# A state-space decoder layer: prologue and tail reordered, two preparations moved to GpSimd, eight factor places

### What is the reference?

```python
def mamba(x, W_dbc, b_dbc, W_dt, b_dt, A_log, D):          # x: (16, 128, 512), 16 states
    A = -exp(A_log)
    deltaBC = x @ W_dbc.T + b_dbc                           # 128 + 16 + 16 columns
    lo, B, C = split(deltaBC, [128, 144])
    delta = softplus(lo @ W_dt.T + b_dt)
    h = associative_scan(exp(delta[..., None] * A), delta[..., None] * B[:, :, None, :] * x[..., None], axis=1)
    return einsum('blds,bls->bld', h, C) + D * x

def cross(x, ctx, mask):
    s = where(mask[:, None, :], einsum('bsd,bmd->bsm', x, ctx) / sqrt(512), -1e30)
    return where(any(mask)[:, None, None], softmax(s) @ ctx, 0)

def ffn(x, factors, bias):                                  # 8 factors of 512 x 512
    return einsum('btd,rde->bte', x, factors) / sqrt(8) + bias

x = layernorm(x + mamba(x, ...))
x = layernorm(x + cross(x, ctx, mask))
x = layernorm(x + ffn(x, factors, bias))
```

### What was edited?

The selection rows (which spread a bias row over its chunk's channels) no longer come by a transfer and a VectorE cast; GpSimd copies them from the identity. The three bfloat16 parts of the feed-forward bias are made by GpSimd ahead of the units; VectorE made them after unit 6. The factor blocks have eight places in SBUF for four, are added from unit 4 at 46 units for 32 blocks (from unit 3 at 42). Two transfers move from ScalarE's queue to SyncE's, the mask's moves forward. The C rows lie in the order step quarter, tile, state, so that a load of several tiles reads one block. 38 idle matmuls stand for 30. In the prologue the second tile's C transpose comes ahead of the first tile's delta transpose, and the mask's expansion ahead of the first softplus end. The tables of the first and the last tiles change.

```diff
-RF = 4
+RF = 8
-WARM = 30
+WARM = 38
-PROJECT = dict(lo=12, copy_lo=13, ct=13, copy_ct=13, z0=16, z1=17, store_ct=17, scale_x=15, sp_abs=18, sp_exp=18,
+PROJECT = dict(lo=12, copy_lo=13, ct=13, copy_ct=14, z0=16, z1=17, store_ct=17, scale_x=14, sp_abs=18, sp_exp=18,
...
-    2: dict(lo=1, copy_lo=2, ct=3, copy_ct=2, z0=4, z1=5, store_ct=4, scale_x=2, sp_abs=4, sp_exp=6, sp_ln=6,
-            softplus_end=7, dT=8, delta_x=8, load_xT=-1, load_x=0),
+    2: dict(lo=1, copy_lo=2, ct=3, copy_ct=2, z0=5, z1=5, store_ct=4, scale_x=0, sp_abs=4, sp_exp=5, sp_ln=6,
+            softplus_end=7, dT=9, delta_x=8, load_xT=-2, load_x=0),
...
-    4: dict(lo=20, copy_lo=21, ct=23, copy_ct=23, z0=26, z1=27, store_ct=26, scale_x=23, sp_abs=27, sp_exp=28,
+    4: dict(lo=20, copy_lo=21, ct=23, copy_ct=23, z0=26, z1=27, store_ct=27, scale_x=23, sp_abs=27, sp_exp=28,
...
-              store_out=25, load_ctxT=9, load_ctx=13)
+              store_out=23, load_ctxT=9, load_ctx=13)
 LATE = {
-    13: dict(z2_mean=12, rstd1=12, z2_shift=14, x2_norm=15, x2T=17, x2T_copy=17, ffn0=18, max=7, rstd0=0,
-            x1_norm=3, x1T=5, x1T_copy=5, scores=6, probs=7, ffn1=20, ffn2=21, ffn3=22, z3_stats=22, z3_mean=23,
-            store_out=27),
-    14: dict(z3_mean=23, probs=9, x1T=6, store_out=23, rstd1=14, pT_copy=12),
-    15: dict(ffn1=21, ffn2=21, pn=9, readout=13, rstd2=24, rstd0=0, x2T_copy=19, probs=9, rv=9, pT=11, pT_copy=11,
-            z2_stats=12, z2_mean=13, rstd1=13, z2_shift=15, x2_norm=17),
+    13: dict(z2_mean=12, rstd1=12, z2_shift=14, x2_norm=15, x2T=18, x2T_copy=18, ffn0=19, max=7, rstd0=0,
+            x1_norm=3, x1T=5, x1T_copy=5, scores=6, probs=7, ffn1=21, ffn2=23, ffn3=23, z3_stats=24, z3_mean=25,
+            store_out=28, rstd2=24, z3_norm=26),
+    14: dict(z3_mean=23, probs=9, x1T=6, store_out=24, rstd1=14, pT_copy=12),
+    15: dict(ffn1=20, ffn2=20, pn=9, readout=13, rstd2=24, rstd0=0, x2T_copy=18, probs=9, rv=9, pT=11, pT_copy=11,
+            z2_stats=11, z2_mean=13, rstd1=12, z2_shift=14, x2_norm=16, x2T=15, ffn0=17, x1_norm=2, ffn3=20, max=7),
 }
-FACTORS = (3, 42)
+FACTORS = (4, 46)
...
-        fac_in = [flat(delta_sb[:, n, 8:12, :]) for n in range(RF)]
+        fac_in = [flat(delta_sb[:, n % C, 8 + 4 * (n // C):12 + 4 * (n // C), :]) for n in range(RF)]
...
-                sp.dma_start(cT[t, :, :], ct_sb[:, :]).then_inc(ct_stored, 16)
+                sp.dma_start(cT[:, t, :, :], ct_sb[:, :]).then_inc(ct_stored, 16)
...
-                src = cT[first:first + n, s:s + Q, :].rearrange("(o j) s n -> o j (s n)", o=1)
+                src = cT[i % IT, first:first + n, :, :].rearrange("(o j) s n -> o j (s n)", o=1)
...
             load_xT(0)
+            sp.dma_start(raw_sb, bias_rows).then_inc(biases_in, 16)
+            sp.dma_start(ident_sb[:, :], ident).then_inc(ident_in, 16)
             sp.dma_start(A_sb[:, :, :], A_log).then_inc(alog_in, 16)
             load_xT(1)
             load_x(0)
             load_x(1)
+            sp.dma_start(mask_sb[:, :], mask).then_inc(mask_in, 16)
             load_xT(2)
-            sp.dma_start(mask_sb[:, :], mask).then_inc(mask_in, 16)
...
+            def select_chunks():
+
+                pool.wait_ge(ident_in, 16)
+                for part in range(PARTS):
+                    rows = slice(32 * part, 32 * part + 32)
+                    ones = ident_sb[rows, 32 * part:32 * part + C].rearrange("p (c a) -> p c a", a=1)
+                    nc.gpsimd.tensor_copy(in_chunks(sel_sb[rows, :]), ones.to_broadcast((32, C, P))).then_inc(sel_ready, 1)
+
+            def split_ffn_bias():
+
+                for part in range(PARTS):
+                    v = ffn_raw if part == 0 else ffn_rest
+                    nc.gpsimd.tensor_copy(ffn_part_sb[:, :], v).then_inc(ffn_step, 1)
+                    pool.wait_ge(ffn_step, 2 * part + 1)
+                    rows = slice(32 * part, 32 * part + 32)
+                    nc.gpsimd.tensor_copy(ffn_bias_sb[rows, :], ffn_part_sb[rows, :]).then_inc(ffn_bias_ready, 1)
+                    pool.wait_ge(ffn_bias_ready, part + 1)
+                    if part < PARTS - 1:
+                        nc.gpsimd.tensor_tensor(ffn_rest, v, ffn_part_sb[:, :], ALU.subtract).then_inc(ffn_step, 1)
+                        pool.wait_ge(ffn_step, 2 * part + 2)
...
+            select_chunks()
+
+            pool.wait_ge(sel_ready, PARTS)
             pool.wait_ge(D1_ready, 1)
             scale_x(0)
             scale_x(1)
+            pool.wait_ge(xd_ready, 2)
+            pool.wait_ge(ffn_bias_in, 16)
+            split_ffn_bias()
...
             proj_ct(0)
             proj_lo(1)
             proj_bc(1)
+            proj_ct(1)
             proj_dT(0)
             proj_z(1, range(C))
-            proj_ct(1)
...
             dve.wait_ge(biases_in, 16)
-            split(raw_sb, rest_sb, biases_sb, NB, 0)
-            dve.wait_ge(sel_in, 16)
-            nc.vector.tensor_copy(sel_sb[:, :], sel_raw).then_inc(sel_ready, 1)
+            split_biases()
...
             copy_ct(0)
+            expand_mask()
             softplus_end(0)
...
-                if k == 3:
-                    expand_mask()
-                if k == 6:
-                    dve.wait_ge(ffn_bias_in, 16)
-                    split(ffn_raw, ffn_rest, ffn_bias_sb, D, 1)
...
-    cT = nc.dram_tensor("c_spread", (NT, S, P), F32, kind="Internal").ap()
+    cT = nc.dram_tensor("c_spread", (IT, NT, Q, P), F32, kind="Internal").ap()
```

More of the change, by code:

```diff
@@ L134, in at_least, with decoder_layer @@
         eng.wait_ge(sem, value)
-def decoder_layer(nc, x, xT, ctx, ctxT, mask, WdbcT, b_lo, bias_rows, ffn_bias_rows, WdtT, A_log, Dv, factors, ident, sel_rows,
+def decoder_layer(nc, x, xT, ctx, ctxT, mask, WdbcT, b_lo, bias_rows, ffn_bias_rows, WdtT, A_log, Dv, factors, ident,
                   cT, out):
@@ L166, in decoder_layer @@
         ffn_bias_sb = sb("ffn_bias_sb", KB, D, dt=BF16)
-        ones_sb = sb("ones_sb", KB, P, dt=BF16)
+        ones_sb = sb("ones_sb", P, P, dt=BF16)
         mhalf_sb = sb("mhalf_sb", P, 1)
@@ L204, in decoder_layer @@
         rv_sb = sb("rv_sb", P, NT)
-        raw_sb, rest_sb, sel_raw = prod_sb[0:KB, 3, 0, 0:NB], prod_sb[0:KB, 3, 1, 0:NB], prod_sb[0:KB, 4, 0, :]
+        raw_sb, rest_sb = prod_sb[0:KB, 3, 0, 0:NB], prod_sb[0:KB, 3, 1, 0:NB]
         ffn_raw, ffn_rest = C_sb[0:KB, 1, 2, :], C_sb[0:KB, 1, 3, :]
-        part_sb = sb("part_sb", KB, D, dt=BF16)
+        part_sb = sb("part_sb", KB, NB, dt=BF16)
+        ffn_part_sb = sb("ffn_part_sb", KB, D, dt=BF16)
         mask_sb = sb("mask_sb", 1, NT * P, dt=U8)
-        fac_in = [flat(delta_sb[:, n, 8:12, :]) for n in range(RF)]
+        fac_in = [flat(delta_sb[:, n % C, 8 + 4 * (n // C):12 + 4 * (n // C), :]) for n in range(RF)]
         bx_ps = ps("bx_ps", P, 2, W)
@@ L240, in bc_bank @@
             return y_ps[:, 1 + t, :] if t < 2 else pj_ps[:, :]
-        Wdbc_in, Wdt_in, blo_in, ident_in, Dv_in, alog_in, mask_in, biases_in, ffn_bias_in, sel_in = map(
-            sem, ("Wdbc_in", "Wdt_in", "blo_in", "ident_in", "Dv_in", "alog_in", "mask_in", "biases_in", "ffn_bias_in",
-                  "sel_in"))
+        Wdbc_in, Wdt_in, blo_in, ident_in, Dv_in, alog_in, mask_in, biases_in, ffn_bias_in = map(
+            sem, ("Wdbc_in", "Wdt_in", "blo_in", "ident_in", "Dv_in", "alog_in", "mask_in", "biases_in", "ffn_bias_in"))
         xT_loaded, x_loaded, C_loaded = sems("xT_loaded", RX), sems("x_loaded", 2), sems("C_loaded", 2)
@@ L247, in decoder_layer @@
         ct_stored, out_stored = sem("ct_stored"), sems("out_stored", 2)
-        zeroed, A_exp, A_ready, D1_ready, neg_ready, ones_ready, mhalf_ready, sel_ready, bias_step, biases_ready, first_ready, bc_ready = map(
+        zeroed, A_exp, A_ready, D1_ready, neg_ready, ones_ready, mhalf_ready, sel_ready, bias_step, biases_ready, first_ready, bc_ready, ffn_step, ffn_bias_ready = map(
             sem, ("zeroed", "A_exp", "A_ready", "D1_ready", "neg_ready", "ones_ready", "mhalf_ready", "sel_ready",
-                  "bias_step", "biases_ready", "first_ready", "bc_ready"))
+                  "bias_step", "biases_ready", "first_ready", "bc_ready", "ffn_step", "ffn_bias_ready"))
         fac_added, fsum_copied, F_ready = map(sem, ("fac_added", "fsum_copied", "F_ready"))
@@ L281, in store_ct @@
                 sp.wait_ge(ct_copied, t + 1)
-                sp.dma_start(cT[t, :, :], ct_sb[:, :]).then_inc(ct_stored, 16)
+                sp.dma_start(cT[:, t, :, :], ct_sb[:, :]).then_inc(ct_stored, 16)
             def load_C(i):
                 first, n = lanes(i)[0], len(lanes(i))
-                s = Q * (i % IT)
                 sp.wait_ge(ct_stored, 16 * (lanes(i)[-1] + 1))
@@ L354, in _ @@
         def _(pool):
-            nc.gpsimd.memset(ones_sb[:, :], 1.0).then_inc(ones_ready, 1)
             nc.gpsimd.memset(mhalf_sb[:, :], -0.5).then_inc(mhalf_ready, 1)
@@ L397, in _ @@
             nc.scalar.preload_act_table_set("natural_log_exp_and_others")
[L398 to L401, removed]
```

(32 more changed lines are left out.)

### What does the profiler show before the change?

One profiled execution on the slowest core, in us unless ns is written; L12 is line 12 of the kernel. 1 busy time (PEld: TensorE's weight loads), 2 busy tenths in 40 slices (PEclk: granted clock), 3 DMA queues, 4 the chain that ended last, 5 costly groups with the idle time before them and its releaser, 6 DMA issues.

```text
span 502.3 us, 8909 instructions
## 1 busy us (share of the span) xinstructions
PE 458.0 (91%) x3294; PEld 385.8 (77%) x3294; DVE 415.1 (83%) x601; ACT 394.5 (79%) x742; POOL 364.9 (73%) x330
## 2 busy tenths in 40 slices
PE   8875979798999999999999999999999999989785
PEld 7775979797878787878787888878787777877552
DVE  2769767689898989898998989898989999997533
ACT  2757867798989898989989898989898978785211
POOL 0353849589787879697888878787879798979201
PEclk9977979899999999999999999999999999999789
DMA  6174456645161514251432325151523222220201
GB/s 196 48 249 137 137 163 147 199 118 110 36 134 44 127 65 125 64 119 52 93 96 66 104 72 120 44 146 44 127 64 85 65 64 63 65 85 0 85 21 42
DMA packets 26381, 47.99 MB, mean 96 GB/s; under 512 B 2881, under 2 KB 3361, under 8 KB 26338
## 3 DMA queue, kind: packets, MB, share of 16 engines
q1 hardware_dynamic: 25394, 46.51, 34.0%
q10 hardware_dynamic: 944, 0.92, 0.6%
HBM read 43.09 MB, written 4.33 MB: 94 GB/s over the span
## 4 chain that ended last, share of the span: by engine, by line
PE 59%; DVE 25%; DMA 8%; issue 4%; ACT 2%; POOL 1%; ACTq 0%; SPq 0%; POOLq 0%; DVEq 0%
DVE h_sb L864 17%; PE y_ps L538 13%; PE bx_ps L538 13%; PE at_ps L679 8%; PE at_ps L538 4%; DMA delta_sb<-in_factors 3%; PE pj_ps L538 3%; PE pj_ps L646 3%; PE pj_ps L548 3%; PE pj_ps L571 2%; PE pj_ps L554 2%; DMA xT_in<-in_xT 2%; DVE st_sb L799 2%; PE at_ps L663 2%; DMA prod_sb<-in_sel_rows 2%
## 5 line engine op out<-in xcount | busy, mean ns | idle before, releaser
L388 POOL TENSOR_TENSOR h_sb<-h_sb,C_sb 128x512 f32<-128x512 f32 x256 | 321.6, 1277 | 61.0 <-DVE h_sb L864 60.2
L864 DVE TENSOR_TENSOR_SCAN h_sb<-a_sb,bx_ps 128x512 f32<-128x512 f32 x256 | 304.3, 1208 | 26.1 <-PE bx_ps L538 21.6
L434 ACT ACTIVATE a_sb<-delta_sb,A_sb 128x508 f32<-128x508 f32 (+3 forms) x304 | 189.2, 642 | 2.6 <-DVE h_sb L864 2.6
L538 PE MATMUL bx_ps<-ident_sb,prod_sb 128*128 128x128 f32 x1024 | 159.6, 279 | 12.9 <-DVE h_sb L864 11.5
L448 ACT ACTIVATE prod_sb<-dx_sb,BC_sb 128x512 f32<-128x512 f32 x240 | 170.4, 713 | 0.7 <-PE bx_ps L538 0.7
L538 PEld LDWEIGHTS bx_ps<-ident_sb,prod_sb 128*128 128x128 f32 x1024 | 121.5, 143 | 61.7 <-issue 35.2
L538 PE MATMUL y_ps<-ident_sb,h_sb 128*128 128x128 f32 x1024 | 154.8, 275 | 0.1
L538 PEld LDWEIGHTS y_ps<-ident_sb,h_sb 128*128 128x128 f32 x1024 | 121.4, 142 | 0.8 <-issue 0.5
L367 POOL TENSOR_TENSOR rstd_sb<-ve_sb,mhalf_sb 128x1 f32<-128x1 f32 x48 | 26.3, 548 | 58.9 <-DVE ve_sb L805 57.9
L679 PE MATMUL at_ps<-F_sb,x2T_sb 128*128 128x512 f32 x96 | 49.1, 593 | 0.0
L799 DVE BATCH_NORM_STATS2 st_sb<-at_ps 128x6 f32<-128x512 f32 x24 | 16.7, 696 | 20.1 <-PE at_ps L663 14.1
(11 more groups left out here) (134 smaller groups left out, 448.0 us busy)
## 6 DMA issues: line engine op xcount, KB each, us to landing
C_sb<-c_spread SPq DMA_DIRECT2D x13, 1024.0 KB, 9.1
delta_sb<-in_factors SPq DMA_DIRECT2D x32, 256.0 KB, 3.4
xT_in<-in_xT SPq DMA_DIRECT2D x16, 256.0 KB, 8.9
x_in<-in_x SPq DMA_DIRECT2D x16, 256.0 KB, 9.1
ctxT_in<-in_ctxT SPq DMA_DIRECT2D x14, 256.0 KB, 2.7
ctx_in<-in_ctx SPq DMA_DIRECT2D x14, 256.0 KB, 2.6
out<-o_sb SPq DMA_DIRECT2D x14, 256.0 KB, 2.0
C_sb<-c_spread SPq DMA_DIRECT2D x2, 768.0 KB, 6.5
```

The lines of the kernel that those rows point to most:

```text
L388: nc.gpsimd.tensor_tensor(h, h, C_sb[:, v.i % 2, v.n, :], ALU.mult).then_inc(hc_ready, 1)
L434: nc.scalar.activation(a_sb[:, g % RA, 0:n, r, 1:], delta_sb[:, c, lanes(i)[0]:lanes(i)[-1] + 1, 1:], ACT.Exp, scale=A_sb[:, c, s:s + 1]). ...
L538: return nc.tensor.matmul(dst, src, ident_sb[:, :], start=start, stop=True, is_transpose=True, skip_group_check=True)
L864: nc.vector.tensor_tensor_scan(h_sb[:, k % RH, :], flat(a_sb[:, v.group % RA, v.n, :, :]), bx_ps[:, k % 2, :], 0.0, ALU.mult, ALU.add).the ...
```

### How fast was the old version?

| | |
|---|---|
| time, median of 3 (range) | 501.94 us (500.13 to 502.69) |
| time of the profiled execution | 504.12 us |
| its span | 502.3 us |
| busy PE / DVE / ACT / POOL | 458.0 / 415.1 / 394.5 / 364.9 us |
| granted PE clock, mean | 0.966 |
| chain that ended last, by engine | PE 59%, DVE 25%, DMA 8%, issue 4% |
| transfers | 47.99 MB, mean 96 GB/s |

### Faster or slower?

New time over old: 0.9598, so faster.

The changed kernel takes 481.28 us (median of 4, 480.39 to 481.37) against 501.03 us (median of 4); the ratio is 0.9598, 95% interval 0.9548 to 0.9648. That is 20 us faster. The forecast was 492 us with a range of 485 to 500 us, so the direction was right and the size was half of the measured one. The profiled execution took 480.39 us (504.12 before), so the two profiles lie 23.7 us apart and the medians 19.8: 504.12 us lies above the other executions of the kernel before (499.40 to 502.69 us).

The account below looks back on a forecast made before the run. TensorE, busy some 96% from about 100 to 440 us, was taken as unchanged there, so only the start and the tail could move: 501.9 - 6 (start) - 4 (end) = 491.9 us. Predicted 492 us, range 485 to 500.

Parts of the forecast that it names:

- the start: First 100 us: fewer TensorE waits, earlier factors and less time at a lowered clock, 6 us in sum.
- The split of the feed-forward bias: Before the third tile's softplus end: moving it off VectorE gains 3.5 us; it hides in POOL's idle 16.7 to 21.9 us.
- the waits for the softplus end: TensorE waits 5.21 us at 44.59 us for the third tile; 3.5 us of it counted as gain.
- the first factor: TensorE waits 1.53 us for it at 28.77 us, named among what can move at the start.
- Eight places and earlier queueing: At the start: factors one unit later with eight places, and transfers queued earlier, give about 1 us.
- The first matmuls: Prologue: no gain; the selection rows' 0.85 us is spent again on idle matmuls and the second tile's C transpose.
- The clock: At the start: waits lower it, 0.66 granted from 40 to 50 us; fewer gaps return about 1.5 us.
- the new order of the last tiles: Chain after the last scan: last tile goes ahead of tile 13's work; 5.8 us, of which 4 counted.
- tile 13's norm: In the last tile's chain at the end: 0.81 us of tile 13's normalisation, part of the 5.8 us.
- the steady part: From about 100 to 440 us: TensorE busy some 96%, same work in both kernels, nothing in the change touches it.
- The case for slower: Third tile's x and next C rows land late behind 2 MB of factors, costing one 10 us transfer: 506 us; slower 0.05.

### Why was the prediction right in direction and half the size?

**The main cause of the 20 us is that TensorE is no longer starved in the first 40 of the 256 units.** In the profiles unit 37 starts 18.9 us earlier (84.48 us, 103.42 before), of 23.7 us in all. The prediction gave the start 6 us. Between units 0 and 20, where the waits lie that it had named, 6.3 us were gained; its sum had no gain ahead of unit 0, where 4.0 us came, and no wait between units 20 and 37, where 8.6 us came. Three parts of the change carry the gain. Their separate figures overlap, because a wait in one part changes what the next one meets, so they are not to be added up.

- The transfers. With the C rows side by side put into the kernel before, alone, it took 493.91 us for 500.66. With the C rows apart as before, four factor places and the old pace of factor additions put back together into the changed kernel, it took 494.63 us for 481.28.
- The prologue. Put back whole into the changed kernel (30 idle matmuls, the selection rows by a transfer, the old queues and order) it cost 5.3 us (486.58 us).
- The split of the feed-forward bias. Back on VectorE it cost 5.8 us (487.09 us).

**The prediction named the waits for the softplus end (5.21 us) and for the first factor (1.53 us) as what could move at the start; the list ended too early, and this is the step that failed most.** The kernel before has two more waits for transfers behind them, and it has them where the clock then falls (timeline of the kernel before, wait in brackets):

```profile
68.97 2.08 PE L548 MATMUL pj_ps<-xT_in,WdbcT_sb 128*128 128x128 f32 x8 [3.18 <-DMA xT_in<-in_xT]
...
92.77 1.11 PE L538 MATMUL at_ps<-ident_sb,delta_sb 128*128 128x128 f32 x4 [1.86 <-DMA delta_sb<-in_factors]
```

The chain of waits through the first 70 us showed the first of them before the result was known, with 10.15 us from issue to landing of that x, and the sum had no term for it. A 1 MB C load had been issued 2 us ahead of it. In the changed kernel and in the kernel before with the C rows side by side alone TensorE waits for no transfer there, but 1.32 and 1.89 us for VectorE. Two lines of the pages on transfers (C loads: count, KB each, median us from issue to landing; SyncE's queue: packets, MB, share of the 16 engines' time), of the kernel before, of the changed kernel, and of the kernel before with the C rows side by side alone:

```profile
C_sb<-c_spread SPq DMA_DIRECT2D x13, 1024.0 KB, 9.1
q1 hardware_dynamic: 25394, 46.51, 34.0%
```

```profile
C_sb<-c_spread SPq DMA_DIRECT2D x13, 1024.0 KB, 4.8
q1 hardware_dynamic: 19698, 46.64, 28.5%
```

```profile
C_sb<-c_spread SPq DMA_DIRECT2D x13, 1024.0 KB, 4.9
q1 hardware_dynamic: 19442, 46.51, 28.1%
```

A load of four tiles read four blocks of 2 KB (four states of 128 numbers of 4 bytes) for each partition and now reads one of 8 KB. The kernel moves 20,317 packets where it moved 26,381, and a 1 MB load lands in about half the time. Between units 20 and 37 the changed kernel is 8.6 us faster than before, and the kernel before with this one part 7.5 us. The Trainium skill, "DMA: Bandwidth & Descriptors", section "Measured (HBM→SBUF, 128 partitions, SWDGE, issued from GpSimd)", gives 6.15 us for a 1 MB transfer through another path. The 4.8 us from issue to landing here is shorter, so that figure is no bound for these loads.

**Eight places and earlier queueing were given 1 us together.** The places alone are worth nothing now: with four the changed kernel took 481.56 us. With the C rows apart alone it took 483.24 us, which is within the noise, with both at the new pace of additions 485.83 us, and with the old pace as well 494.63 us, 13.3 us more. They stand in for each other, so undoing one of them shows almost nothing of what the group does.

**The first matmuls were to gain nothing; they gained 4 us.** The prediction took the 0.85 us that TensorE waits for the selection rows as the whole and set longer idle matmuls and the C transpose against it. The first scan started at 20.52 us and now starts at 16.52. But the transfer of the selection rows is itself on the chain that reaches the first scan: 7.89 us from its issue, then VectorE's cast, then the matmul that reads the rows. The chain's line and that matmul before, and the matmul in the changed kernel, in which GpSimd has made the rows by then:

```profile
3.10 7.89 DMA prod_sb<-in_sel_rows
11.50 0.61 PE L576 MATMUL pj_ps<-sel_sb,biases_sb 96*128 96x512 bf16 x1 [0.85 <-DVE sel_sb L753]
```

```profile
8.77 0.38 PE L601 MATMUL pj_ps<-sel_sb,biases_sb 96*128 96x512 bf16 x1
```

So 2.7 of the 4.0 us are gained up to this matmul and 1.3 behind it. The wait was 0.85 us only because a second limit lay close by: TensorE was busy with slow matmuls until 10.6 us, and the rows were ready at 11.5. Taking one limit away leaves the other, and the change took both. In the kernel before the prologue's matmuls ran at the low one of TensorE's two levels, 1.2 GHz, and in the changed kernel at 2.4 GHz from about 6 us on. The first lines are before, the second after:

```profile
8.57 2.07 PE L571 MATMUL pj_ps<-lo_sb,WdtT_sb 128*128 128x128 f32 x8 [0.20 <-DMA WdtT_sb<-in_WdtT]
...
12.12 1.92 PE L548 MATMUL y_ps<-xT_in,WdbcT_sb 128*128 128x128 f32 x8
```

```profile
7.80 1.13 PE L596 MATMUL pj_ps<-lo_sb,WdtT_sb 128*128 128x128 f32 x8 [0.59 <-ACT lo_sb L431]
...
9.10 1.05 PE L573 MATMUL y_ps<-xT_in,WdbcT_sb 128*128 128x128 f32 x8
```

The idle matmuls now last until the first weights have landed (1.05 to 5.3 us; before, 0.99 to 4.37 us and a wait of 0.35). They are not the whole: with 30 of them the first scan came at 17.84 us, and with the whole prologue put back at 20.71 us. In that run the matmuls from 13.9 us on ran at the high level, and the first scan came no earlier than in the kernel before: the selection rows landed at 12.2 us there and held the chain again. How much of it the queues and the order give by themselves was not separated.

**The split was the part that was read rightly.** Of the 5.21 us wait for the third tile's softplus end 3.5 us were counted for moving the split of the feed-forward bias to GpSimd; 0.74 us of that wait are left. Put back on VectorE, the split delays the stretch from unit 6 to unit 9 by 4.4 us, and the kernel by 5.8 us. That GpSimd can hide it is right too: the changed kernel does it there between 12.2 and 18.6 us, and GpSimd's first product starts at 18.67 us, 0.95 us after its scan's end, without TensorE waiting for it.

**The clock was given 1.5 us and is a larger term.** In the kernel before 23.6 us between 20 and 100 us were granted half the clock, in the changed kernel 6.8 us of the first 100. The slow matmuls of the first 21 us in the kernel before come on top of that. Each of the four stretches began in a wait of TensorE or right behind one. Between units 20 and 27 the lead grew by 5.4 us, of which the wait for x explains 1.9 (3.18 us, where the changed kernel waits 1.32 us for another engine); some 3.5 us are left for the 6.8 us at half the clock. The Trainium skill, "TensorE: Matmul & The Clock Gate", section "HAM oscillation — how this bites in real kernels", counts throttled time times one half: 3.4 us as an estimate by that page. The trace agrees: 3.5 us.

**In the tail 4 us were forecast for the new order of the last tiles and 3.7 us were seen, for another reason: that they agree is luck.** The changed kernel needs 34.7 us from the start of the last scan on, the kernel before 38.4, but that one met 10.3 us at half the clock there:

```profile
471.50:481.80 10.30, 9.14 (x30) 6.09 (x29) 2.23 (x9) 2.57 (x8) 0.55 (x1) 0.50 0.09 32
```

With the old tables in the changed kernel the stretch was 35.9 us with 3.4 us at half the clock. The new tables with as long a low stretch in the tail gave 35.6 to 36.3 us in four other kernels, and the kernel before with the C rows side by side, which has the old tables, 36.0 us. So at the same clock the two orders take the same time, and no gain of the new one is shown. A part of the reading was wrong as well: the 0.81 us taken for tile 13's norm is written to `o_sb`, which tile 13 does not use, and it is in the new chain unchanged.

**That nothing in the change touches the steady part was wrong by 1.7 us.** From unit 60 to 255 the changed kernel takes 322.33 us, and with the old tables put back 324.04. The difference is some 0.19 us in each step of the long part, in which the C copy stands one unit later, the scaling of x one earlier and the store of the output two earlier; which of the three gives it was not tried.

**The case for slower, that 2 MB of factors ahead of the third tile's x would make it land late, did not come.** TensorE has no wait for a transfer of x in the changed kernel. With the C rows apart alone it had one again, of 1.9 us for the fifth tile's x.

### What carries over to other kernels?

Follow the chain of waits through the whole start, not up to the first large wait, and give each wait on a transfer its own term, with the low-clock stretch behind it: here a 3.2 us wait for x and the low stretch behind it cost 5.4 us against the changed kernel. A wait is only the distance to the next limit: 0.85 us of waiting for the selection rows stood in front of a matmul that now starts 2.7 us earlier, as the slow matmuls ahead of it went too. When transfers are late, look at the size of the block that is read in one piece before adding buffers; four 2 KB pieces made one of 8 KB brought a 1 MB load from 9.1 to 4.8 us. Undo related parts together as well as singly: C rows (2 us, within the noise) and places (0 us) cost 13 us as a group with the old pace of additions.

### What did the runs show of the hardware that was not expected?

- The granted clock in the profile reads 1.00 for the first 20 us of the kernel before, while eight matmuls of one form take 2.07 us there against 1.06 us at 22.8 us, although TensorE was busy for 17.5 of these 20 us. In these traces the durations, not the clock row, tell the level at the start.
- How long the clock is low differs between executions. The mean granted clock of the kernel before ran from 0.956 to 0.981 in its executions. The first low stretch lasts 6.8 us in the changed kernel and 3.4 us with the old tables put back, whose work up to there is the same. The kernel with four places, no slower than the changed one, was granted 0.62 from 16.7 to 30 us, and its unit 2 started 0.85 us later than the changed kernel's:

```profile
16.70:30.00 13.30, 11.05 (x64) 10.50 (x64) 11.19 (x14) 8.77 (x23) 10.13 (x10) 0.62 0.62 212
```

- A low stretch met in the tail costs 0.9 to 1.6 us when it is 3.4 us long, so a tail can't be judged by one profile each of two kernels.
